# Two attentions begun under the last down products of the feed-forward ahead of them, tokens by halves, and the second layer's spread values in a new place

## Chip, cores and metric

One Trainium2 chip, one of its cores. The time is device microseconds of one execution. PE is TensorE, DVE is VectorE, ACT is ScalarE, POOL is GpSimd, SP is the engine whose queue issues nearly all DMAs.

## What is computed

Four layers over x (4 batches x 256 tokens x 256), each a cross attention to a context of 4 x 64 rows. x is handled as 8 tiles of 128 tokens, q = 0 to 7; all arithmetic is fp32 (the feed-forward products are split in two fp32r parts).

```python
# layer 0 ("L0"): attention over tokens and context, RMS norm, feed-forward
x = x + gelu(rmsnorm(attn0(ctx, x) @ out_w + out_b + x) @ mlp_w1 + b1) @ mlp_w2 + b2
# layer 1 ("L1", second attention): 32 query heads of 8, 8 key heads, 64 keys
x = layernorm(softmax(q k^T / sqrt(8) + mask) v @ Wo + bo + x) * gamma + beta
# layer 2 ("L2"): two cross attentions of 16 heads x 128 with a bias key, then a feed-forward
x = x + cross(ln(x)); x = x + cross(ln(x)); x = x + gelu(ln(x) @ w_fc1 + b) @ w_fc2 + b
# layer 3 ("L3", last attention): 16 heads of 16, 64 keys; then a feed-forward
h = x + softmax(q k^T / 4, masked) v @ cproj_w + cproj_b;  x = h + gelu(ln(h) @ fc_w + b) @ proj_w + b
```

(q of layer 3 comes from ln(x).)

## The kernel before

Each engine has its own program, written out by hand; engines meet at semaphores only, and each runs its instructions strictly in order. So what stands ahead in a queue is always done first, and a wait holds everything behind it.

PSUM is used as rings. `wide` has three tiles of 1024 columns; `take_wide` takes the one free longest among those allowed and waits until its last reader has drained it. Scores take tiles 0 and 1 (`SCORES`), turned probabilities tile 2 (`TURNS`). `narrow` has two tiles of 512 columns, taken in turn, which down products, attended values and projections share.

**Feed-forward** (`mlp`, n = 0, 1, 2). Tokens go by halves of 512. PE: `up(half, fp)`, four of 12 products each, with `down(q)` for two token tiles (48 products each) after them; the order is up(0,0..3), up(1,0), down(0), down(2), up(1,1..3), down(4), down(6). ACT applies the gelu to each `up` tile, DVE splits it in two parts (`hidden`). After a `down`, DVE adds it to the residual (`add_residual`).

**Second attention** (`base["1"]`, 16 units, two per token tile). After the feed-forward PE turns all of x (`turn("x1T")`), makes all queries (`queries`), and then loops over steps: scores of unit step+3, turn of the probabilities of unit step, values of step-1, projection. DVE before its loop widens `mask3` and spreads `v1` in 16 copies into `vpad1` in `region`, which POOL has zeroed after the last down product. In the loop DVE does in step s `middle(s)` (sums and reciprocal) and `front(s+2)` (scores times scale plus mask, row maximum, its negative); ACT copies the turned probabilities of s and takes the exponentials of s+2; POOL does `normalize(s)` and `shift(s+2)` (12 of 16 heads), and for even steps an `add_row`. The last two units (`LATE`) are normalized on DVE. POOL's two `multiply_wq` (each two 128x1024 products for layer 2, on weights that SP loads once down product 7 is there) stand ahead of its loop. A token tile's projection is added by DVE and its statistics taken (`stream_norm`), and POOL takes the power for the norm (`rstd_of`).

**Last attention** (`base["3"]`, 8 units, one per token tile). The same loop, with norm 5 ahead of it (`norm_turn(5)`, `queries(3, ...)`) and norm 6 behind it for the last feed-forward. PE has spare products against idleness (`idle_products`) ahead of it and within.

`mlp(2)` may begin its first `up` when DVE has split the first half of the input (`x_parts(2, 0)`) and the first two weight parts (`weights_low`).

## Time and profile before

| | us |
|---|---|
| median of 3 runs | 750.37 |
| the 3 runs | 742.66, 752.0, 750.37 |
| the profiled execution, by the clock of the runs | 744.77 |
| its span, first to last instruction | 743.0 |
| PE busy, DVE, ACT, POOL | 676.0, 487.4, 362.9, 311.9 |

In the profile, the second attention with what leads up to it lies from 198.8 us (second half of the first feed-forward) to 310.6 (first product of layer 2), the last attention from 600.3 to 690.1 (first product of the last feed-forward). Busy times are sums over the span and overlap one another. Rows give start and duration in us; in brackets stands the idle time of the engine ahead of a row, and the work that ended it.

### The profile page before, as it was taken

What the parts mean: (1) busy time and instruction counts of PE and PEld (TensorE: products, weight loads), DVE (VectorE), ACT (ScalarE), POOL (GpSimd) and SP (SyncE); (2) the same over time, 40 slices, a digit from 0 to 9 for tenths busy, and PEclk for the clock granted to TensorE, in tenths of its full rate; (3) what the DMA queues carried; (4) which work ended last, traced back from release to release, by engine and by line L of the source; (5) the groups of instructions that cost most, each with busy time, mean ns of one, the idle gap of its engine ahead of it and who ended that gap; (6) DMA issues with size and microseconds to landing.
All of it is one profiled execution on the core that took longest, in us unless ns stands there. A gap on an engine that the chain in (4) does not pass through costs nothing.

```text
span 743.0 us, 11768 instructions
## 1 busy us (share of the span) xinstructions
PE 676.0 (91%) x4312; PEld 480.8 (65%) x4312; DVE 487.4 (66%) x848; ACT 362.9 (49%) x963; POOL 311.9 (42%) x306
## 2 busy tenths in 40 slices
PE   8789999898998887699999999999998999987898
PEld 7555556466983554567746877764776897455698
DVE  4356568757359999856555774436587774698544
ACT  2144444437344777555656535746651422585311
POOL 5034264534017999375135556004356223483100
PEclk9788999999999999999999999999999999998999
DMA  7955675000015000072420002230000003000000
GB/s 201 252 157 159 152 208 139 2 30 1 1 50 178 1 0 3 0 228 86 143 84 1 2 1 85 86 115 0 1 0 1 1 2 113 1 1 1 0 29 30
DMA packets 41010, 47.24 MB, mean 64 GB/s; under 512 B 5793, under 2 KB 35066, under 8 KB 40954
## 3 DMA queue, kind: packets, MB, share of 16 engines
q1 hardware_dynamic: 39784, 45.47, 20.9%
q10 hardware_dynamic: 1170, 1.02, 0.6%
q8 instruction: 35, 0.57, 0.3%
q14 instruction: 21, 0.17, 0.1%
HBM read 38.24 MB, written 8.13 MB: 62 GB/s over the span
## 4 chain that ended last, share of the span: by engine, by line
PE 62%; DVE 24%; ACT 5%; issue 3%; POOL 3%; DMA 2%; ACTq 0%; SPq 0%; DVEq 0%; POOLq 0%
PE narrow_ps L537 9%; PE wide_ps L518 8%; PE wide_ps L890 7%; PE narrow_ps L912 6%; PE wide_ps L832 5%; PE narrow_ps L720 5%; PE wide_ps L873 4%; DVE mx L1488 3%; DVE scoresb L1484 3%; PE wide_ps L570 3%; PE wide_ps L860 3%; DVE sums L1508 2%; PE wide_ps L656 2%; DVE mx L1570 2%; DVE region L1643 2%
## 5 line engine op out<-in xcount | busy, mean ns | idle before, releaser
L1768 POOL TENSOR_TENSOR rstd<-veps,mhalf 128x1 f32<-128x1 f32 x56 | 33.2, 594 | 163.4 <-DVE veps L1412 157.2
L1792 POOL TENSOR_TENSOR probs<-scoresb,rcp 128x1024 f32<-128x1024 f32 x36 | 70.2, 1950 | 26.9 <-DVE rcp L1513 26.8
L1111 ACT ACTIVATE probsT<-wide_ps 128x1024 f32<-128x1024 f32 x40 | 41.1, 1027 | 63.5 <-PE wide_ps L570 63.4
L537 PE MATMUL narrow_ps<-wstream_r,hidden 128*128 128x256 f32 x576 | 70.9, 284 | 0.3 <-DVE xB L1440 0.3
L537 PEld LDWEIGHTS narrow_ps<-wstream_r,hidden 128*128 128x128 f32 x576 | 70.4, 191 | 1.1 <-DVE xB L1440 0.5
L518 PE MATMUL wide_ps<-xq_r,wstream_r 128*128 128x512 f32 x192 | 63.7, 415 | 3.2 <-DVE xq_r L1452 3.2
L1570 DVE TENSOR_REDUCE mx<-wide_ps 128x2 f32<-128x640 f32 x64 | 49.5, 817 | 22.5 <-PE wide_ps L656 22.4
L570 PEld LDWEIGHTS wide_ps<-ident,probs 128*128 128x128 f32 x320 | 36.5, 143 | 42.3 <-issue 39.7
L570 PE MATMUL wide_ps<-ident,probs 128*128 128x128 f32 x320 | 43.1, 278 | 20.6 <-POOL probs L1792 16.3
L832 PE MATMUL wide_ps<-scoresb_r,probs_r 128*128 128x256 f32 x256 | 54.2, 295 | 6.5 <-DVE wstream_r L1624 4.2
L890 PE MATMUL wide_ps<-region,actT 128*128 128x512 f32 x128 | 57.3, 595 | 1.4 <-ACT scoresb L1250 1.4
L912 PE MATMUL narrow_ps<-region,probsT 128*128 128x256 f32 x256 | 57.7, 379 | 0.0
L1168 ACT ACTIVATE scoresb<-wide_ps,col 128x512 f32<-128x512 f32 x48 | 30.4, 685 | 55.0 <-PE wide_ps L518 54.7
L1764 POOL TENSOR_TENSOR xB<-xB,rows 128x256 f32<-128x256 f32 x40 | 30.3, 765 | 54.4 <-DVE rows L1695 53.8
L832 PEld LDWEIGHTS wide_ps<-scoresb_r,probs_r 128*128 128x128 f32 x256 | 41.6, 189 | 17.1 <-issue 10.5
L912 PEld LDWEIGHTS narrow_ps<-region,probsT 128*128 128x128 f32 x256 | 47.5, 190 | 5.8
L1624 DVE TENSOR_TENSOR wstream_r<-wstream,probs_r 128x256 fp32r<-128x256 f32 x64 | 30.7, 523 | 30.3 <-ACT probs_r L1323 30.3
L1781 POOL TENSOR_TENSOR scoresb<-scoresb,mx 128x768 f32<-128x768 f32 x24 | 36.8, 1535 | 26.5 <-DVE negmx L1489 26.4
L518 PEld LDWEIGHTS wide_ps<-xq_r,wstream_r 128*128 128x128 f32 x192 | 37.5, 199 | 12.9 <-DVE xq_r L1452 4.4
L1250 ACT ACTIVATE scoresb<-wide_ps,negmx 128x64 f32<-128x64 f32 x128 | 39.3, 336 | 12.6 <-DVE negmx L1499 12.5
L1440 DVE TENSOR_TENSOR xB<-narrow_ps,xB 128x256 f32<-128x256 f32 x48 | 20.1, 419 | 34.5 <-PE narrow_ps L537 23.6
L890 PEld LDWEIGHTS wide_ps<-region,actT 128*128 128x128 f32 x128 | 23.8, 190 | 28.9 <-issue 23.9
(198 smaller groups left out, 1591.0 us busy)
## 6 DMA issues: line engine op xcount, KB each, us to landing
wstream<-in_L_xattn_wk SPq DMA_DIRECT2D x8, 512.0 KB, 3.9
wstream<-in_L_xattn_wv SPq DMA_DIRECT2D x8, 512.0 KB, 5.2
wstream<-in_L_xattn_wo SPq DMA_DIRECT2D x8, 512.0 KB, 3.9
qrow<-qscratch SPq DMA_DIRECT2D x16, 192.0 KB
xq<-in_wqT SPq DMA_DIRECT2D x6, 512.0 KB, 4.9
kscratch<-kparts SPq DMA_DIRECT2D x8, 320.0 KB, 2.5
qscratch<-qparts SPq DMA_DIRECT2D x8, 256.0 KB, 3.1
wstream<-in_L_xattn_mlp_w SPq DMA_DIRECT2D x4, 512.0 KB, 4.3
```

The lines of the kernel that those rows point to most:

```text
L518: m = mm(ps[:, j * 512:(j + 1) * 512], w1[pw][:, kc, f * P:(f + 1) * P], xparts[px][:, kc, half * 512:(half + 1) * 512], start=kc == 0 and ...
L537: m = mm(ps[:, 0:D], hidden[:, ph, f, qoff((q + i) % 4)], w2[pw][:, f, :], start=f == 0 and part == 0, stop=f == NF - 1 and part == 2)
L570: m = nc.tensor.transpose(ps[:, j * P:(j + 1) * P], probs[:, u % 2, j * P:(j + 1) * P], ident[:])
L720: m = mm(ps[32 * j:32 * j + 32, o:o + S], lhs, rhs, start=k in (0, 5), stop=k in (4, 7))
L832: last = mm(ps[:, m * 256:(m + 1) * 256], w[:, m, kc, :], cparts[:, part, kc, :], start=kc == 0 and i == 0, stop=kc == NC - 1 and i == 2)
L890: m = mm(ps[:, g * 512:(g + 1) * 512], actT[:, c, qoff(q)], G[:, c, 8 * g:8 * g + 8, b * T:(b + 1) * T], start=c == 0, stop=c == NC - 1)
L912: m = mm(ps[:, 0:D], probsT[:, u % 2, r * P:(r + 1) * P], VW[:, q // 2, r, :], start=r == 0, stop=r == 7)
L1111: nc.scalar.activation(dst, src, ACT.Identity, **kw).then_inc(ring.drained[ring.slot(key)], 1)
L1250: ins = nc.scalar.activation(scoresb[:, u % 3, h * T:(h + 1) * T], wide_ps[:, wide.slot(key), h * T:(h + 1) * T], ACT.Exp, scale=SCALE2, b ...
L1570: v.tensor_reduce(mx0[:, half % 2, qh, pl:pl + 3:2], ps[:, :, 0:KEYS0], AX, ALU.max).then_inc(wide.drained[wide.slot(key)], 1)
L1781: g.tensor_tensor(s3[:, DIRECT:], s3[:, DIRECT:], mx[:, u % 3, DIRECT:].unsqueeze(2).broadcast_to([P, 16 - DIRECT, T]), ALU.subtract).then ...
L1792: g.tensor_tensor(probs[:, u % 2, :].rearrange("p (h k) -> p h k", h=16), s3, rcp[:, u % 3, :].unsqueeze(2).broadcast_to([P, 16, T]), ALU. ...
```

## The change

1. **Second attention by halves.** PE turns tokens 0 to 3 behind up(1,2) and makes their queries behind up(1,3) (`early1`), both in wide tile 2. `attend1` then runs the loop with `down(4)` in step -2 and `down(6)` in step 1, the turn of tokens 4 to 7 in step 2 and their queries in step 3, in tile 2 between the turned probabilities. ACT follows with the same places (`turned`, `queries_half`). DVE adds products 4 and 5 in step -1, 6 and 7 in step 1.
2. **Spread values rehoused.** `vpad1` moves from `region` to four 512-column pieces of small tiles that are free by then; POOL zeroes them once the values are there, and DVE makes the mask and the 16 copies in fours between its splits of the second half (`early1`).
3. **POOL.** The two `multiply_wq` move into the loop, behind `shift` in steps 9 and 11.
4. **Last attention by halves.** All four engines have a written-out order (`attend3`): four units of the first half among down(4) and down(6), then norm 5 and queries of the second half, norm 6 of the first half, `x_parts(2, 0)` already ahead of `middle3(4)`, and units 4 to 7.
5. The `idle_products` ahead of and within both attentions go; the three ahead of each later feed-forward stay.

The diff, cut to its core:

```diff
-        vpad1 = region[:, 0:2048].rearrange("p (b r n) -> p b r n", b=B, r=16)
+        vpad1_mem = [wkrep[:].rearrange("p a b n -> p (a b n)"), v_w3[:].rearrange("p c n -> p (c n)")] + [
+            ctxD[:].rearrange("p c b a k -> p (c b a k)")[:, i * 512:(i + 1) * 512] for i in range(2)]
+        vpad1 = [x.rearrange("p (r n) -> p r n", r=16) for x in vpad1_mem]
...
# PE
+            def queries_half(layer, w, half, among):
+                ps, filled = take_wide(("q", layer, half), 2, among)
+                for c in range(NC):
+                    for kc in range(NC):
+                        m = mm(ps[:, c * 512:(c + 1) * 512], w[:, kc, c * P:(c + 1) * P],
+                               actT[:, kc, half * 512:(half + 1) * 512], start=kc == 0, stop=kc == NC - 1)
+                m.then_inc(filled, 1)
...
                 for fp in range(1, NF // 2):
                     up(1, fp)
+                    if early:
+                        early(fp)
+                if rest:
+                    rest(down)
+                    return
                 for q in range(NQ // 2, NQ, 2):
                     down(q)
...
-                if u in (base["1"], base["3"]):
-                    idle_products(ps, 3)
...
-            turn("x1T", xA, lambda q: pe.wait_ge(*narrow.empty(("down", 0, q))))
-            pe.wait_ge(load["w1"], 32)
-            queries(1, q_w1, "x1T")
...
+            def early1(fp):
+                if fp == 2:
+                    tokens1(0)
+                if fp == 3:
+                    queries1(0)
+
+            def attend1(down):
+                n1 = len(units1)
+                for step in range(-3, n1 + 2):
+                    if step + 3 < n1:
+                        scores1(step + 3)
+                    if 0 <= step < n1:
+                        turn_probs(base["1"] + step)
+                    if 0 <= step - 1 < n1:
+                        values1(step - 1)
+                    if step - 2 >= 0 and units1[step - 2][1] == 1:
+                        q = units1[step - 2][0]
+                        project(1, q, out_w1, [("ao", 1, q, 0), ("ao", 1, q, 1)])
+                    if step == -2:
+                        down(4)
+                    if step == 1:
+                        down(6)
+                    if step == 2:
+                        tokens1(1)
+                    if step == 3:
+                        queries1(1)
+
+            mlp(0, 0, last_projections0, early1, attend1)
...
+            def attend3(down):
+                scores3(0)
+                scores3(1)
+                down(4)
+                scores3(2)
+                turn3(0)
+                scores3(3)
+                turn3(1)
+                values3(0)
+                down(6)
+                values3(1)
+                turn3(2)
+                project3(0)
+                values3(2)
+                turn3(3)
+                project3(1)
+                values3(3)
+                project3(2)
+                norm_turn(5, (1,), SCORES)
+                project3(3)
+                pe.wait_ge(*wide.empty((("ln", 5), 1)))
+                queries_half(3, w3[0], 1, TURNS)
+                scores3(4)
+                scores3(5)
+                norm_turn(6, (0,), TURNS)
+                scores3(6)
+                turn3(4)
+                scores3(7)
+                turn3(5)
+                values3(4)
+                turn3(6)
+                values3(5)
+                project3(4)
+                turn3(7)
...
# ACT
+            mlp(1, ACT.Gelu, "L2_b_fc1", (4, "L2_ln_mlp_scale", "L2_ln_mlp_offset"), early3)
+            exp3(0)
+            exp3(1)
+            turned3(0)
+            exp3(2)
+            turned3(1)
+            attended3(0)
+            exp3(3)
...
+            norm_turned(5, "L3_ln1_w", "L3_ln1_b", (1,))
+            queries_half(3, "L3_q_b", 1)
+            norm_turned(6, "L3_ln2_w", "L3_ln2_b", (0,))
+            exp3(4)
+            exp3(5)
+            turned3(4)
+            exp3(6)
+            weights_high2(0)
...
# DVE
+            def early1(fp):
+                if fp == 0:
+                    dve.wait_ge(load["masks"], 32)
+                    link(v.tensor_scalar(mask3[:].rearrange("p b k -> p (b k)"), mask3i, 0, NEG3, ALU.is_equal, ALU.mult))
+                    dve.wait_ge(*wide.empty(("v", 1)))
+                    dve.wait_ge(vzero, 3)
+                b = fp
                 for c in range(NC):
                     for i in range(2):
-                        dst = diagonal(region, b * 512 + c * 256 + 8 * i, [(64, 4), (48, 2), (1, 8)])
+                        dst = diagonal(vpad1_mem[b], c * 256 + 8 * i, [(64, 4), (48, 2), (1, 8)])
...
+                    stream_norm(1, q, done1(step - 1), ("proj", 1, q), xA, 2)
+                    if step == -1:
+                        for q in (4, 5):
+                            add_residual(("down", 0, q), xA, q, 1)
+                    if step == 1:
+                        for q in (6, 7):
+                            add_residual(("down", 0, q), xA, q, 1)
...
+            def attend3():
+                front3(0)
+                front3(1)
+                middle3(0)
+                middle3(1)
+                residual5(4)
+                residual5(5)
+                front3(2)
+                front3(3)
+                middle3(2)
+                residual5(6)
+                residual5(7)
+                middle3(3)
+                norm(5, 7)
+                for q in range(4):
+                    residual6(q)
+                norm(6, 3)
+                front3(4)
+                front3(5)
+                x_parts(2, 0, [wide.empty((("ln", 6), 0))])
+                middle3(4)
+                front3(6)
+                middle3(5)
+                front3(7)
+                weights_low(2, 0)
+                middle3(6)
+                residual6(4)
+                middle3(7)
...
# POOL
-            pool.wait_ge(*narrow.full(("down", 0, NQ - 1)))
-            g.memset(region[:, 0:2048], 0.0).then_inc(vzero, 1)
-            for n in range(2):
-                multiply_wq(n)
-            pool.wait_ge(*wide.full(("x1T", 1)))
+            pool.wait_ge(*wide.full(("v", 1)))
+            for b in range(B):
+                ins = g.memset(vpad1_mem[b], 0.0)
+            ins.then_inc(vzero, 1)
+            pool.wait_ge(*wide.full(("x1T", 0)))
...
             def rows_between1(step):
+                if step == NQ:
+                    pool.wait_ge(*wide.full(("x1T", 1)))
                 if 0 <= step < 2 * NQ and step % 2 == 0:
                     add_row(step // 2, xA, xA, "L1_bo")
+                if step in (9, 11):
+                    multiply_wq(step // 2 - 4)
...
+            rows5(3)
+            shift3(0)
+            shift3(1)
+            normalize3(0)
+            normalize3(1)
+            rstd_of(5, 4)
+            rstd_of(5, 5)
+            shift3(2)
+            shift3(3)
+            normalize3(2)
+            rstd_of(5, 6)
+            rstd_of(5, 7)
+            normalize3(3)
+            for q in range(4):
+                rstd_of(6, q)
+            for q in range(4, NQ):
+                rows5(q)
+            shift3(4)
+            shift3(5)
```

## Rows read from the trace of the kernel before

**Rows 1.** The page: the chain that ended last, by engine.

```profile
PE 62%; DVE 24%; ACT 5%; issue 3%; POOL 3%; DMA 2%; ACTq 0%; SPq 0%; DVEq 0%; POOLq 0%
```

**Rows 2.** Windows: span, busy of PE, PEld, DVE, ACT, POOL, then clock.

```profile
260.00:280.00 20.00, 17.00 (x124) 9.69 (x122) 19.33 (x32) 15.65 (x55) 18.11 (x14) 1.00 0.00 0
```

**Rows 3.** Groups by line, 200 to 330 us: busy us, mean ns, idle.

```profile
L789 PE MATMUL wide_ps<-region,xq 128*128 128x512 f32 x64 | 30.8, 606 | 2.9 <-DVE scoresb L1484 1.5 <-ACT xq L1111 1.4
L1792 POOL TENSOR_TENSOR probs<-scoresb,rcp 128x1024 f32<-128x1024 f32 x14 | 26.6, 1903 | 0.0
L1781 POOL TENSOR_TENSOR scoresb<-scoresb,mx 128x768 f32<-128x768 f32 x16 | 24.0, 1503 | 9.5 <-DVE negmx L1489 9.4
...
L1488 DVE TENSOR_REDUCE mx<-scoresb 128x16 f32<-128x1024 f32 x16 | 19.5, 1220 | 0.6
L1484 DVE SCALAR_TENSOR_TENSOR scoresb<-wide_ps,mask 128x1024 f32<-128x1024 f32 x16 | 18.7, 1168 | 0.0
...
L1111 ACT ACTIVATE probsT<-wide_ps 128x1024 f32<-128x1024 f32 x16 | 16.4, 1024 | 17.9 <-PE wide_ps L570 17.8
L1508 DVE TENSOR_REDUCE sums<-scoresb 128x12 f32<-128x768 f32 x16 | 15.1, 946 | 0.8 <-ACT scoresb L1239 0.8
...
L1805 POOL TENSOR_TENSOR wprod<-wstream,rows 128x1024 f32<-128x1024 f32 x2 | 4.8, 2390 | 2.2 <-DMA wstream<-in_wqT 2.2
```

**Rows 4.** DVE in order of time, second attention.

```profile
219.12 1.70 DVE L1617 TENSOR_SCALAR mask<-headbuf 128x256 f32<-128x256 uint8 x1
220.85 11.74 DVE L1643 COPY region<-v 64x64 f32<-64x64 f32 x16
232.63 1.22 DVE L1484 SCALAR_TENSOR_TENSOR scoresb<-wide_ps,mask 128x1024 f32<-128x1024 f32 x1
...
263.80 1.16 DVE L1484 SCALAR_TENSOR_TENSOR scoresb<-wide_ps,mask 128x1024 f32<-128x1024 f32 x1
...
302.05 0.95 DVE L1508 TENSOR_REDUCE sums<-scoresb 128x12 f32<-128x768 f32 x1 [0.16 <-ACT scoresb L1239]
```

**Rows 5.** The 16 copies: shortest, median, longest in ns.

```profile
L1643 DVE COPY region<-v x16: 186/192/2296, 220.9 to 230.4; 64x64 f32<-64x64 f32 x16
```

**Rows 6.** POOL in order of time, 222 to 296 us.

```profile
222.84 2.42 POOL L1805 TENSOR_TENSOR wprod<-wstream,rows 128x1024 f32<-128x1024 f32 x1 [2.17 <-DMA wstream<-in_wqT]
...
281.80 1.90 POOL L1792 TENSOR_TENSOR probs<-scoresb,rcp 128x1024 f32<-128x1024 f32 x1
...
295.79 1.91 POOL L1792 TENSOR_TENSOR probs<-scoresb,rcp 128x1024 f32<-128x1024 f32 x1
```

**Rows 7.** PE in order of time, second attention.

```profile
220.82 7.10 PE L496 MATMUL wide_ps<-actT,wsmall 128*128 128x512 f32 x16 [0.34 <-ACT actT L1111]
...
310.60 0.36 PE L832 MATMUL wide_ps<-scoresb_r,probs_r 128*128 128x256 f32 x1 [0.95 <-DVE wstream_r L1624]
```

**Rows 8.** Chain in order of time: us, length, what.

```profile
198.98 8.19 PE wide_ps L518 x36
207.17 11.59 PE narrow_ps L537 x96
```

**Rows 9.** DVE in order of time, last attention.

```profile
636.51 1.23 DVE L1484 SCALAR_TENSOR_TENSOR scoresb<-wide_ps,mask 128x1024 f32<-128x1024 f32 x1 [10.92 <-PE wide_ps L937]
...
650.65 1.16 DVE L1484 SCALAR_TENSOR_TENSOR scoresb<-wide_ps,mask 128x1024 f32<-128x1024 f32 x1
```

**Rows 10.** PE in order of time, into the last feed-forward.

```profile
690.09 0.73 PE L518 MATMUL wide_ps<-xq_r,wstream_r 128*128 128x512 f32 x2 [1.83 <-DVE xq_r L1452]
691.76 0.50 PE L518 MATMUL wide_ps<-actT_r,wstream_r 128*128 128x512 f32 x1 [0.94 <-DVE actT_r L1454]
```

**Rows 11.** Windows without PE work, and after such: clock before DMA share.

```profile
295.00:297.00 2.00, 0.00 (x0) 0.00 (x0) 1.93 (x4) 2.00 (x10) 2.00 (x3) 1.00 0.02 4
675.00:677.00 2.00, 2.00 (x20) 1.16 (x20) 1.86 (x6) 1.56 (x2) 0.94 (x2) 0.50 0.00 0
693.00:695.00 2.00, 2.00 (x6) 1.52 (x6) 0.00 (x0) 0.00 (x0) 0.00 (x0) 0.50 0.00 0
```

242 lines of the change are left out of this document (144 added, 98 removed).

## Prediction

> **What bounds the kernel now.** I read the page's chain first. It lies 62% on PE and 24% on DVE [rows 1]. So a change of order pays only where PE stands still, and the two attentions are such places. Second view: windows inside the second attention. In 20 us DVE is busy 19.33, POOL 18.11 and PE 17.00 [rows 2]. DVE sets the pace there, but POOL has only a tenth to spare and PE 15%: whatever is put into this loop on POOL or PE finds little room. Third view: the costs of one unit [rows 3]. DVE's `front` is 1.17 + 1.22 + 0.2 = 2.6 us, its `middle` 0.95 + 0.25 = 1.2; POOL's `normalize` is 1.90 and its `shift` 1.50.
>
> Fourth view: DVE in order of time at the entry [rows 4]. Behind the last down product it makes the mask (1.70 us) and 16 copies (11.74 us together), and only at 232.63 its first `front`. Meanwhile it is nearly idle under the down products, which end at 207.17 + 11.59 = 218.8 [rows 8]. In the last attention the first `front` comes at 636.51 after 10.92 us of waiting [rows 9]. These two entries are what the change is after.
>
> **The spread values.** The 16 copies have a median of 0.192 us and a longest of 2.296 [rows 5]. Four were held, each while POOL was in a product of `multiply_wq`, the first of which starts at 222.84 and takes 2.42 [rows 6]. So alone they cost 16 x 0.192 = 3.1 us, not 11.74. In the new place POOL is idle, and DVE needs 1.7 + 3.1 = 4.8 us more between the splits of the second half. I count it as covered: it is through at 212.4, and the first scores come later (below). By the mean of the rows instead (11.7 us) DVE would be free only at 220.5, and the stage 5 us later.
>
> The Trainium skill, "SBUF — State Buffer", section "SBUF: two separate sides", says that VectorE and GpSimd share one port pair as an exclusive lock held for a whole instruction, for VectorE operations in a 2-port mode or with two SBUF inputs. The held copies agree with it: they speak for 3.1 us, and the sum above goes by the copies' median anyway.
>
> **Second attention, the first half.** I follow each queue in its written order, with durations from the rows and 0.1 us for a hand-over. up(1,1..3) from 198.98 with 8.19 [rows 8] and the turn of four tiles (estimate 1.0, half of the 2.0 between the end of the down products and the queries at 220.82 [rows 7, 8]) end at 208.1; the queries of one half are half of 7.10 [rows 7], behind the ACT copy at 208.4, to 212.0; ACT copies them (2 x 0.65, an estimate from 1.02 for 1024 columns [rows 3] with the start of each) to 213.3; the 64 instructions of 16 units' scores are busy 30.8 us [rows 3], so one unit takes 1.9. First `front` at 215.4 instead of 232.63: **a lead of 17.2 us**.
>
> Where it goes:
> - DVE does two fronts to 220.6, then waits for down products 4 and 5. PE started them at 217.1, behind the scores of units 0 and 1, and needs 11.59 / 2 = 5.8: 222.9. Idle 1.7, adds 0.9.
> - middle(0), front(2), middle(1), front(3) to 231.2. Then it waits for product 6. PE's queue has turn(0) and turn(1) ahead, which wait for POOL's two normalizations (226.6, 231.6), so down(6) starts at 233.2; its second narrow tile waits 1 us for ACT's `attended(0)`. Product 6 is there at 239.2. DVE idle **8.1**.
> - The turn and queries of the second half put 1.0 + 3.55 on PE into steps 2 and 3, and both use tile 2, so that turn(3) waits for ACT's copy of the tokens and turn(4) for that of the queries. front(7) waits 2.5 us for its scores, middle(6) 1.3 for its exponentials.
> - Result: front(8) at 262.2 instead of 263.80 [rows 4]. **-1.6 us** is left of 17.2.
>
> **POOL's two `multiply_wq`.** Each is two products of 2.4 us [rows 3, 6], 9.6 together. Before, they lay under DVE's copies and cost only those. Now they stand in the loop at steps 9 and 11. From normalize(10) at 281.80 to normalize(13) at 295.79 [rows 6] POOL has three normalizations, three shifts, two added rows and two powers: 5.7 + 4.5 + 2.6 (the last an estimate, 0.65 for each of the four short ones) = 12.8 in 14.0 us, so 1.2 is free. normalize(13) comes 9.6 - 1.2 = 8.4 late, and through turn(13), ACT's copy and the exponentials of 15 so does middle(15), at 302.05 before [rows 4]. Behind it the queue runs as before to the first product of layer 2, at 310.60 [rows 7]. Behind the waiting queue of POOL stand the shifts too, so DVE, ACT and PE all wait with it. **+8.4**; bounds 4.8 (half of it falls into gaps that the first half's delays opened) and 9.6. SP loads those weights some 20 us later, long ahead of step 9, so that costs nothing. Second attention: -1.6 + 8.4 = **+6.8**.
>
> **Last attention.** By the same working the first `front` is at 616.3 instead of 636.51 [rows 9], a lead of 20.2. It goes thus: the exponentials of 1 hold middle(1) 1.4; the power for norm(5,4) stands behind two normalizations on POOL and holds DVE 1.5, so front(2) comes at 629.5. ACT's order has exp(2) and turned(1) ahead of attended(0), which therefore ends at 636.3, and down(6) on PE, begun at 629.7, stands 4.5 us for its second tile; it ends at 639.9. DVE's middle(3) is through at 643.9, POOL's normalize(3) at 645.9, then one behind the other turn(3), values(3), project(2), the turn of norm 5, its copy, the queries (3.55) and their copy to 657.0, the scores: front(4) at 659.0 instead of 650.65 [rows 9], 8.3 **late**. This is repaid at the other end: norm 6 of the first half and its split are done by 666, so the last project at 690.3 is followed by the three idle products (six instructions at the pace of the scores, 2.7) and the first `up` at once, 693.0 to 695.7. Before, its first product stood at 690.09, then waited for DVE to 691.76 [rows 10] and ran at clock 0.50 in the window at 693 [rows 11], to the same 695.8. **0 us**; bounds -9 (front(4) no later than before) and +5.
>
> **PE's clock.** Without PE work for 2 us at 295 the clock stayed 1.00; in the last attention, after gaps, it was 0.50 at 675, that is 1.2 instead of 2.4 GHz [rows 11]. The change makes such gaps: 4.5 us at down(6), about 6 ahead of turn(4) of the last attention, and those in POOL's stage; the idle products are gone. A stretch of 4 us of work at half clock costs 2. I take **+3** (one or two more than before); bounds 0 and +10.
>
> **Sum.** 6.8 + 0 + 3 = +10 on the profiled execution's own 744.77 (span 743.0 and 1.8 around it): 755. The median of the three runs stands 5.6 above that execution, so 760.4; I say **760**, 1.3% slower. What a measurement of this kernel can tell from no change is about 2%, 15 us.
>
> **The rivals.**
> - *The forecast* (0.45): 753 to 767. For it: POOL's 18.11 of 20.
> - *The slow clock* (0.28): each lengthened gap leaves PE at half clock, and turn, values, project and queries on the path double: +10 and +3 for the ends of the loops, so 6.8 + 13 = +20: 770, up to 780. For it: the 0.50 at 675. Against it: the 1.00 at 295.
> - *POOL's work is swallowed* (0.17). The delays of steps 2 to 6 leave POOL waiting, and with bound 4.8 the second attention ends -1.6 + 4.8 = +3; with +0 for the clock and -4 for the last one, 749. Against it: the delays are over by step 8, and POOL's queue can't run ahead of DVE.
> - *The lead stands, faster* (0.10). Place: down(6) in the last attention. If ACT frees the narrow tile in time, PE saves 4.5 there, the adds and everything to the queries follow, and front(4) comes at or before 650.65; that is the point from which it decides. Price -9, and with POOL at +4.8 and no clock loss -1.6 + 4.8 - 9 = -6: 744. To pass 2% most of the 17.2 and 20.2 must stand, 730; I give that 0.04 of it.
>
> The doing is certain enough: nothing removes a step, and the order is written out.
>
> **Range and chances.** 743 (the lead stands) to 776 (most of the slow clock) leaves out some 0.2. Faster than 735.4: 0.04; slower than 765.4: the slow clock and the upper edge of the forecast, 0.34; within: 0.62.
>
> **What the profile would show.** Right: 16 copies of 0.19 us, before 213; first `front` near 215 and 616; DVE idle some 8 us ahead of the add of product 6; POOL without idle from step 9 to normalize(13), middle(15) 7 us later than before; down(6) of the last attention split by a gap of 4 to 5; front(4) near 659 plus what came before. Wrong: POOL idle between the two multiplications, copies of over 1 us, or a second query half that doesn't hold turn(3) and turn(4).

## The result, and the profile after the change

The changed kernel takes 766.2 us (median of three runs; a fourth, of 2515 us, is slow and left out) beside 748.4 for the kernel before on the same chip: ratio 1.0236, 95% interval 1.018 to 1.029, slower by 17.7 us. A ratio is taken over all these runs, so it is near the quotient of the medians and not the same. The profiled execution has a span of 766.0 (own time 767.74), 23.0 above that of before. The forecast was 760 in a range of 743 to 776.

Now the rows that answer to those of before. The chain by engine [rows 1], then two windows [rows 2]: span, busy of PE, PEld, DVE, ACT, POOL, clock.

```profile
PE 65%; DVE 19%; ACT 5%; POOL 5%; issue 3%; DMA 2%; ACTq 0%; SPq 0%; DVEq 0%; POOLq 0%
```

```profile
280.00:300.00 20.00, 13.46 (x92) 8.18 (x92) 17.14 (x24) 9.99 (x33) 19.58 (x12) 0.91 0.00 1
300.00:320.00 20.00, 14.51 (x120) 10.36 (x120) 14.88 (x25) 9.76 (x28) 8.47 (x8) 0.66 0.00 1
```

DVE gave up 5% of the chain, PE took 3% and POOL 2%. In 280 to 300 POOL is busy 19.58 of 20 us (17.89 before). Behind it PE's clock falls to 0.66 of full.

DVE in order of time in the second attention [rows 4], and the copies [rows 5]:

```profile
202.32 0.29 DVE L1757 TENSOR_SCALAR mask<-headbuf 128x256 f32<-128x256 uint8 x1
...
216.58 1.23 DVE L1605 SCALAR_TENSOR_TENSOR scoresb<-wide_ps,mask 128x1024 f32<-128x1024 f32 x1 [3.31 <-PE wide_ps L793]
...
241.08 0.42 DVE L1556 TENSOR_TENSOR xq<-narrow_ps,xq 128x256 f32<-128x256 f32 x1 [8.52 <-PE narrow_ps L546]
...
263.69 1.16 DVE L1605 SCALAR_TENSOR_TENSOR scoresb<-wide_ps,mask 128x1024 f32<-128x1024 f32 x1
...
290.99 1.90 DVE L1610 TENSOR_SCALAR negmx<-mx 128x4 f32<-128x4 f32 x1
...
297.21 2.14 DVE L1610 TENSOR_SCALAR negmx<-mx 128x4 f32<-128x4 f32 x1
...
312.02 0.94 DVE L1629 TENSOR_REDUCE sums<-scoresb 128x12 f32<-128x768 f32 x1
```

```profile
L1765 DVE COPY ctxD<-v x8: 180/190/193, 208.8 to 213.1; 64x64 f32<-64x64 f32 x8
```

The mask takes 0.29 us instead of 1.70 and no copy more than 0.193 (nor do the eight that the row leaves out): with POOL idle nothing holds them. The first `front` comes at 216.58. This execution begins up(1,1) at 199.91 in PE's order of time, the one of before at 198.82 (the 198.98 of [rows 8] is where the chain takes it over), so 1.1 us of every later time is not the change's. The lead is 17.1 us. It goes mostly in the 8.52 of waiting for down product 6, 2.44 at front(7) and 0.98 at middle(6); front(8) is at 263.69, with the offset 1.2 us ahead of before. Then the lead turns: middle(15) comes at 312.02, 8.9 late. POOL and PE [rows 6, 7] show by what:

```profile
281.69 2.40 POOL L1973 TENSOR_TENSOR wprod<-wstream,rows 128x1024 f32<-128x1024 f32 x1
284.17 2.34 POOL L1976 TENSOR_TENSOR wstream<-wstream,rows 128x1024 f32<-128x1024 f32 x1
286.47 1.90 POOL L1960 TENSOR_TENSOR probs<-scoresb,rcp 128x1024 f32<-128x1024 f32 x1
...
294.49 2.41 POOL L1973 TENSOR_TENSOR wprod<-wstream,rows 128x1024 f32<-128x1024 f32 x1
296.98 2.34 POOL L1976 TENSOR_TENSOR wstream<-wstream,rows 128x1024 f32<-128x1024 f32 x1
299.28 1.90 POOL L1960 TENSOR_TENSOR probs<-scoresb,rcp 128x1024 f32<-128x1024 f32 x1
```

```profile
288.51 1.94 PE L582 MATMUL wide_ps<-ident,probs 128*128 128x128 f32 x8 [4.14 <-POOL probs L1960]
...
301.32 1.63 PE L582 MATMUL wide_ps<-ident,probs 128*128 128x128 f32 x8 [3.72 <-POOL probs L1960]
...
322.14 0.36 PE L861 MATMUL wide_ps<-scoresb_r,probs_r 128*128 128x256 f32 x1 [0.95 <-DVE wstream_r L1741]
```

The two pairs of weight products stand in POOL's queue ahead of the normalizations at 286.47 and 299.28, PE waits 4.14 and 3.72 us for these, and a turn of 1.04 us then takes up to 1.94. The first product of layer 2 is at 322.14, 11.5 behind before, 10.4 without the offset.

The last attention, DVE [rows 9] and PE [rows 10]:

```profile
627.97 1.23 DVE L1605 SCALAR_TENSOR_TENSOR scoresb<-wide_ps,mask 128x1024 f32<-128x1024 f32 x1 [3.54 <-PE wide_ps L957]
...
674.77 1.23 DVE L1605 SCALAR_TENSOR_TENSOR scoresb<-wide_ps,mask 128x1024 f32<-128x1024 f32 x1 [3.85 <-PE wide_ps L957]
...
691.34 1.23 DVE L1605 SCALAR_TENSOR_TENSOR scoresb<-wide_ps,mask 128x1024 f32<-128x1024 f32 x1 [3.46 <-PE wide_ps L957]
```

```profile
641.09 2.41 PE L546 MATMUL narrow_ps<-wstream_r,hidden 128*128 128x256 f32 x18
647.60 6.33 PE L546 MATMUL narrow_ps<-wstream_r,hidden 128*128 128x256 f32 x30 [4.11 <-ACT xq L1175]
...
686.32 1.94 PE L582 MATMUL wide_ps<-ident,probs 128*128 128x128 f32 x8 [7.28 <-POOL probs L1960]
688.06 3.24 PE L957 MATMUL wide_ps<-region,xq 128*128 128x512 f32 x4
...
697.70 1.94 PE L582 MATMUL wide_ps<-ident,probs 128*128 128x128 f32 x8 [4.96 <-DVE probs L1639]
...
705.80 1.94 PE L582 MATMUL wide_ps<-ident,probs 128*128 128x128 f32 x8 [3.88 <-DVE probs L1639]
...
713.37 2.74 PE L472 MATMUL wide_ps<-rows,ident 128*128 128x512 f32 x6
715.55 1.02 PE L527 MATMUL wide_ps<-xq_r,wstream_r 128*128 128x512 f32 x2
```

From the offset of 11.54 at layer 2's first product the first `front` is at 616.4 in the time of before, front(4) at 663.2 (before: 650.65). Down product 6 stands for 4.11 us in its middle. Units 4 to 7 start into an empty pipeline: PE waits 7.28, 4.96 and 3.88 us ahead of three turns, each of which takes 1.94, and the scores of unit 7, behind the first of them in PE's queue, 3.24 (1.88 for those of unit 3). Clock in windows [rows 11]:

```profile
646.00:654.00 8.00, 6.40 (x36) 6.27 (x40) 2.76 (x7) 3.59 (x13) 3.38 (x2) 0.57 0.01 2
685.00:690.00 5.00, 3.68 (x11) 2.67 (x12) 2.77 (x5) 1.70 (x6) 4.36 (x3) 0.50 0.00 0
```

Three stretches, read from the timelines, serve as rulers below. **S** is the time from the first `front` of the second attention to the first product of layer 2: 105.6 in the changed kernel (216.58 to 322.14). The kernel before, whose first `front` comes later, counts from the same place, 16.7 behind up(1,1): 111.8 - 16.7 = 95.1. **M** goes on to the turn of norm 4's first half (562.84 before, 574.41 after): 252.2 and 252.3. **L** goes from there to the turn of norm 6's second half, in the last feed-forward: 135.6 before (to 698.48), 147.0 after (to 721.42). So 1.1 + 10.4 + 0 + 11.4 = 22.9 of the 23.0. Kernels with the same code in a stretch agree within 1.0 us in S, 0.2 in M and 0.6 in L, except where PE's clock came out differently in the profiled executions; up to 2.9 us go that way, and the text says where.

### The profile page after: what moved, and what is told of

It reads as the page before. It is cut to its first block, busy times and chain, and to the rows that moved or that the text cites. A ratio compares the mean times of both kernels' runs of the same rounds, so it can differ in the third digit from the quotient of the medians.

```text
span 766.0 us, 11718 instructions
## 1 busy us (share of the span) xinstructions
PE 681.0 (89%) x4272; PEld 487.2 (64%) x4272; DVE 483.4 (63%) x848; ACT 364.1 (48%) x967; POOL 312.7 (41%) x309
## 4 chain that ended last, share of the span: by engine, by line
PE 65%; DVE 19%; ACT 5%; POOL 5%; issue 3%; DMA 2%; ACTq 0%; SPq 0%; DVEq 0%; POOLq 0%
PE narrow_ps L546 8%; PE wide_ps L527 7%; PE wide_ps L919 6%; PE narrow_ps L941 5%; PE wide_ps L861 5%; PE narrow_ps L732 4%; PE wide_ps L902 4%; PE wide_ps L582 4%; PE wide_ps L889 2%; POOL probs L1960 2%; DVE mx L1609 2%; DVE scoresb L1605 2%; PE wide_ps L668 2%; PE wide_ps L495 2%; PE narrow_ps L575 2%
## 5 line engine op out<-in xcount | busy, mean ns | idle before, releaser
L582 PE MATMUL wide_ps<-ident,probs 128*128 128x128 f32 x320 | 48.9, 303 | 39.5 <-POOL probs L1960 28.7
L582 PEld LDWEIGHTS wide_ps<-ident,probs 128*128 128x128 f32 x320 | 41.5, 156 | 60.0 <-issue 57.7
L546 PE MATMUL narrow_ps<-wstream_r,hidden 128*128 128x256 f32 x576 | 75.3, 293 | 4.1 <-ACT xq L1175 4.1
L546 PEld LDWEIGHTS narrow_ps<-wstream_r,hidden 128*128 128x128 f32 x576 | 73.6, 200 | 6.2 <-ACT xq L1175 4.3
L861 PEld LDWEIGHTS wide_ps<-scoresb_r,probs_r 128*128 128x128 f32 x256 | 41.6, 189 | 17.1 <-issue 10.5
```

What stands on the lines that cost most here:

```text
L546: m = mm(ps[:, 0:D], hidden[:, ph, f, qoff((q + i) % 4)], w2[pw][:, f, :], start=f == 0 and part == 0, stop=f == NF - 1 and part == 2)
L582: m = nc.tensor.transpose(ps[:, j * P:(j + 1) * P], probs[:, u % 2, j * P:(j + 1) * P], ident[:])
L861: last = mm(ps[:, m * 256:(m + 1) * 256], w[:, m, kc, :], cparts[:, part, kc, :], start=kc == 0 and i == 0, stop=kc == NC - 1 and i == 2)
```

## The experiments

Twelve kernels; each ratio is against the kernel before on the same chip.

| kernel | S | M | L | ratio to before, 95% |
|---|---|---|---|---|
| before | 95.1 | 252.2 | 135.6 | 1 |
| changed | 105.6 | 252.3 | 147.0 | 1.0236 (1.018 to 1.029) |
| old_last | 105.0 | 252.2 | 136.0 | 1.0114 (1.008 to 1.015) |
| late_multiply | 102.6 | 254.9 | 146.4 | 1.0277 (1.0245 to 1.031) |
| attended_first | 104.65 | 252.4 | 140.3 | 1.0205 (1.016 to 1.025) |
| idle_back | 102.8 | 252.3 | 141.0 | 1.0173 (1.014 to 1.021) |
| early_down2 | 97.8 | 252.3 | 136.0 | 1.002 (0.999 to 1.005) |
| spread2 | 98.15 | 252.25 | 135.8 | 1.0057 (1.003 to 1.008) |
| split_multiply | 91.1 | 254.3 | 136.8 | 1.000 (0.997 to 1.003) |
| early_down3 | 95.4 | 252.3 | 142.8 | 1.0105 (1.007 to 1.014) |
| stream3 | 95.15 | 252.3 | 129.3 | 0.9906 (0.987 to 0.994) |
| both_streams | 91.1 | 257.2 | 130.6 | 0.9897 (0.986 to 0.993) |
| pieces | 91.15 | 253.4 | 129.0 | 0.9863 (0.9825 to 0.990) |
| split_input_early | 91.15 | 253.4 | 124.4 | 0.9796 (0.976 to 0.983) |

**old_last: which half costs what.** The changed second attention, and on all engines the last one's lines of the kernel before:

```diff
-            mlp(1, 4, None, early3, attend3)
+            mlp(1, 4)
+            norm_turn(5)
+            pe.wait_ge(load["w3"], 32)
+            queries(3, w3[0], ("ln", 5))
 ...
```

> The changed second attention with the last attention as it was before. The two parts add (theory): the second attention costs 11.5 us on the profiled execution (first product of layer 2 at 322.1 instead of 310.6) and the last one 11.4, so this kernel lies 11.5 us above the kernel before, ratio 1.015, and 11.4 below the changed one. Rival: the loss of the last attention comes from what the second one leaves behind (queues, the clock); then it stays with this kernel, at 1.02 to 1.03. Second rival: the second attention alone is worth less than it looks because the stages behind it catch up; then the ratio is 1.00 to 1.01.

Measured 1.0114: 8.5 us of the 17.7 are the second attention's, the other 9 the last one's; S is that of the changed kernel, L that of before. The parts add, and the first rival falls. The second falls too: M is the 252.2 of before, so nothing behind catches up, though the 1.015 of the theory is only the upper edge of what was measured.

**late_multiply: POOL's weight products out of the loop.**

```diff
-                if step in (9, 11):
-                    multiply_wq(step // 2 - 4)
+                if step in (15, 17):
+                    multiply_wq((step - 15) // 2)
 ...
-                    if step == n1 - 1:
-                        query_shift(0)
                     if step == n1 + 1:
                         split_operands(0)
+                        query_shift(0)
```

> The changed kernel with POOL's two weight products moved out of the loop: behind step 15 and step 17 instead of 9 and 11, where POOL idles from 308.0 to 312.2 and from 312.7 to 320.3; the shift of the first four heads' queries is moved behind the split of the operands on DVE. Theory (POOL's 9.6 us stood in the path, and brought the slow clock of 301 to 319 with them): middle(15) of the second attention 8 to 10 us earlier than in the changed kernel (302 to 304 instead of 312.0), PE's clock 1.0 in 300 to 310, the whole 9 to 11 us shorter, ratio to the kernel before 1.016 instead of 1.031 in the profiled spans. Rival (what is lost is lost to the half clock alone): middle(15) 5 us earlier, clock still 0.6 behind 300. Rival (shared port): the products now hold DVE's own two probability products by up to 2.4 us each, and only 5 to 7 us are won.

middle(15) is at 302.58, 86.6 behind the first `front` instead of 95.4: the 8 to 10 us are there. And yet S is only 3.0 shorter, M 2.7 longer and the ratio no better. DVE, POOL and PE of late_multiply in order of time say where it went:

```profile
303.85 2.85 DVE L1639 TENSOR_TENSOR probs<-scoresb,rcp 128x1024 f32<-128x1024 f32 x1
306.62 2.44 DVE L1536 TENSOR_SCALAR xn<-xq,mv,rstd 128x256 f32<-128x256 f32 x1
...
313.42 5.72 DVE L1741 TENSOR_TENSOR wstream_r<-wstream,probs_r 128x256 fp32r<-128x256 f32 x4
```

```profile
303.26 2.36 POOL L1972 TENSOR_TENSOR wprod<-wstream,rows 128x1024 f32<-128x1024 f32 x1
305.70 3.21 POOL L1975 TENSOR_TENSOR wstream<-wstream,rows 128x1024 f32<-128x1024 f32 x1
...
313.15 2.56 POOL L1972 TENSOR_TENSOR wprod<-wstream,rows 128x1024 f32<-128x1024 f32 x1
315.79 2.40 POOL L1975 TENSOR_TENSOR wstream<-wstream,rows 128x1024 f32<-128x1024 f32 x1
```

```profile
318.62 0.55 PE L861 MATMUL wide_ps<-scoresb_r,probs_r 128*128 128x256 f32 x1 [5.25 <-DVE wstream_r L1741]
```

DVE's probability product takes 2.85 instead of 1.23, the norm 2.44 instead of 0.41, and the four splits of layer 2's first operands 5.72 instead of 1.42; each lies beside a product of POOL. The last of them ends at 319.1, behind POOL's pair, which ends at 318.2. PE waits 5.25 us for them and begins layer 2 at a lower clock (0.55 us for the product that took 0.36). So the rival with the port was the right one, and dearer than the 2.4 each that it was given: it met PE's first operands. POOL's share of the loop is shown (8.9 us, with what the clock has in it: the theory wanted 1.0 in 300 to 310, and it was 0.84); the gaps behind the loop are no free place for POOL's products.

**attended_first: the narrow tile freed early.** ACT's order, and PE's with it:

```diff
             turned3(0)
+            attended3(0)
             exp3(2)
             turned3(1)
-            attended3(0)
 ...
                 scores3(3)
+                values3(0)
                 turn3(1)
-                values3(0)
                 down(6)
```

> The changed kernel, but in the last attention ACT copies the attended values of tokens 0 ahead of the exponentials of 2 (PE makes them ahead of the turn of 1), so the narrow tile that down product 6 wants is free early. Theory: PE's wait of 4.1 us between the two halves of down product 6 goes, its 30 instructions run at full clock (3.6 instead of 6.3 us), front(4) comes 4 to 6 us earlier (669 to 671 instead of 674.8) and the whole is 4 to 6 us shorter, ratio to before 1.024. Rival: the chain over POOL's normalize(3) or the power of norm 5 ends as late as before, front(4) gains 0 to 1.5 us, the whole stays at 1.03 (profiled) or 1.024 (median).

front(4) comes 40.8 us behind front(0) instead of 46.8, L is 6.7 shorter in the profile, as the theory has it; in the medians it is 1.0205 beside 1.0236, and these intervals overlap. The stall that was forecast at down product 6 (4.5, measured 4.11) is a cost of some us, not the whole of 11.4.

**idle_back: what the clock alone costs.**

```diff
                 ps, filled = take_wide(("T", u), among=TURNS)
+                idle_products(ps, {base["1"] + 10: 4, base["1"] + 12: 4, base["1"] + 13: 2, base["1"] + 14: 2,
+                                   base["3"] + 4: 7, base["3"] + 6: 5, base["3"] + 7: 4}.get(u, 0))
                 pe.wait_ge(prob_ready, probcount[u + 1])
```

> The changed kernel with idle products of PE (0.9 us each) put into its waits ahead of the turns of units 10, 12, 13, 14 of the second attention (4, 4, 2, 2) and of 4, 6, 7 of the last (7, 5, 4). Theory (the slow clock is a cost of its own): the granted clock in 301 to 319 and in the second half of the last attention is 1.0 instead of 0.5 to 0.76, turns take 1.0 instead of 1.94 us, and the whole is 5 to 8 us shorter: ratio 1.014 to 1.017 against medians. Rival (PE's pace doesn't matter there, DVE and POOL set it): the clock rises and the time stays within 2 us of the changed kernel, ratio 1.02 to 1.03; a little slower if the idle products outlast the waits.

Windows of idle_back, columns as above, clock behind the five busy times:

```profile
300.00:320.00 20.00, 15.58 (x144) 10.34 (x144) 17.78 (x32) 11.51 (x32) 9.01 (x9) 1.00 0.01 2
685.00:690.00 5.00, 4.46 (x18) 1.96 (x11) 3.50 (x5) 4.31 (x13) 4.89 (x4) 1.00 0.00 0
```

The clock is 1.00 where the changed kernel had 0.66 and 0.50. S is 2.8 shorter, L 6.0 (M is the same); the distance from middle(15) to layer 2's first product is 8.55 again, exactly that of before (302.05 to 310.60), where the changed kernel had 10.1. The ratio falls by 0.6%, 4.7 us, its interval overlapping that of the changed kernel by a little. So with the better clock 8.8 of the 23 us of the spans go, 4.7 of the 17.7 of the medians, and not the rest.

Not all of the 8.8 is the idle products' doing. Of the 6.0 in L, 2.1 lie ahead of front(4), where idle_back adds none. Its rest of down product 6, behind the same wait of 4.11 us, took 5.34 us instead of the 6.33 shown above:

```profile
642.98 5.34 PE L546 MATMUL narrow_ps<-wstream_r,hidden 128*128 128x256 f32 x30 [4.11 <-ACT xq L1177]
```

What the idle products stand beside in L, from front(4) on, is 3.9 us shorter (42.7 instead of 46.65).

**early_down2, spread2: the order of the second attention.** On old_last; PE has now `down(6)` in step -1 behind the scores of units 2 and 3, ahead of the first turn:

```diff
+                    if step == -1:
+                        scores1(3)
+                        down(6)
                     if step == 1:
-                        down(6)
-                    if step == 2:
                         tokens1(1)
-                    if step == 3:
+                    if step == 2:
                         queries1(1)
```

> The kernel old_last (changed second attention, last one as before), but in the second attention PE makes down products 6 and 7 ahead of the first turn of probabilities (behind the scores of units 2 and 3) and the turn and queries of the second half one step earlier. Theory (the lead goes because down product 6 stands behind turns 0 and 1, which wait for POOL): DVE's wait ahead of the add of product 6, 8.5 us in the changed kernel, falls to 1 to 3, front(4) comes 5 to 7 us earlier measured from front(0), 20 instead of 26.7 us behind it, and 4 to 6 us of it stand at the end: ratio to before 1.004 to 1.006 where old_last had 1.011. Rival (the tile shared by turns, tokens and queries is the bound): the same time is lost in steps 2 to 6, front(8) stays at 47 to 48 us behind front(0), ratio 1.010 or more.

spread2 adds, on POOL:

```diff
-                if step in (9, 11):
-                    multiply_wq(step // 2 - 4)
+                if 5 <= step < 13:
+                    for k in range(2 * (step - 5), 2 * (step - 4)):
+                        multiply_piece(*divmod(k, 8))
```

> As early_down2, but POOL's two weight products are cut into 16 pieces of one head (0.6 us each), two in each of steps 5 to 12. The shared port says that DVE is then held by at most one short piece, and PE never waits 4 us. Theory: no PE wait of 3.7 or 4.1 us, PE's clock 1.0 in 280 to 320, and POOL's slack of some 2 us in 20 plus the lead takes part of the 9.6: 3 to 5 us less than early_down2, ratio 0.998 to 1.001. Rival (POOL has no slack, the sum of its work counts): the loop is as long as in early_down2, within 1 us, and only the clock is better.

front(4) is 21.8 us behind front(0) instead of 26.75, front(8) 41.6 instead of 47.85, S is 7.2 shorter than in old_last: 1.002, more than the theory had. The lead went where the prediction said, at down product 6 behind turns 0 and 1, and can be had back by order alone (no run parts the move of `down(6)` from that of the turn and queries). spread2 is no shorter (S 98.15), and its ratio is 0.4% above that of early_down2, the intervals overlapping: the 9.6 us of POOL count whole or in pieces, with POOL busy 19.50 and 19.61 of 20 us in the windows 260 to 280 and 280 to 300. The rival was right: my slack of 2 us in 20 is not there once the loop runs at POOL's pace.

**split_multiply: the first pair into a gap of POOL (step 4), the second behind the loop and DVE's splits.** DVE's `query_shift(1)`, which reads the second pair's result, moves behind it. POOL's lines:

```diff
+                    if first == base["1"] and step == 4:
+                        multiply_wq(0)
                     if shifts and step + 2 < n:
                         shift(first + step + 2)
 ...
             attend(base["1"], len(units1), 1, done1, None, rows_between1)
+            pool.wait_ge(kv_split, 2)
+            multiply_wq(1)
```

> As early_down2, but POOL's first pair of weight products stands in step 4, where POOL idles for 3.0 us (246.5 to 249.5) while the second half's scores are late, and the second pair behind the loop and behind DVE's split of the first operands, so that it holds no product of DVE that PE waits for. Theory (the two pairs are still what the loop pays, 8 of the 9.6 us): 3 us of the first and all 4.8 of the second are won, middle(15) comes 80 to 82 us behind front(0) instead of 89.3, the first product of layer 2 90 to 92 behind it instead of 97.8, ratio to before 0.992 to 0.995. Rival (without the products DVE's own work and the ends of the loop bind): 3 to 4 us are won, ratio 0.997 to 0.999. Rival (shared port): the second pair holds DVE's splits for heads 2 and 3 and the first products of layer 2 lose 4 us again, ratio 1.00.

S is 91.1, layer 2 starts 3.9 us ahead of before, as the theory had it; and the ratio is 1.000. The stretches behind give it back. M takes 254.3 instead of 252.2: DVE is held beside POOL's second pair, and PE waits 3.02 us for two splits. So the third rival holds, at 2.1 us and not 4. The rest is the clock, far from POOL's pair. L, whose code is that of before, is 136.8: the first product of the last feed-forward comes 127.2 us into L in both kernels, behind the same waits of DVE's input split (1.83 or 1.85, and 0.94 us), and from there to the end of L split_multiply needs 9.6 us and before 8.4. It makes four pairs of products in 1.05 us each where before has two.

**early_down3, stream3: the order of the last attention.** Both have the second attention of before. early_down3 moves `down(6)` ahead of `turn3(0)`, with the adds, norms and first copies that follow from it. stream3 moves the second half's norm, turn and queries too, and lets units 4 to 7 follow the first four without a break; PE's order in stream3:

```diff
+                down(6)
+                scores3(3)
+                turn3(0)
+                values3(0)
+                norm_turn(5, (1,), SCORES)
+                turn3(1)
+                pe.wait_ge(*wide.empty((("ln", 5), 1)))
+                queries_half(3, w3[0], 1, SCORES)
+                values3(1)
+                project3(0)
+                scores3(4)
 ...
```

PE's order in early_down3:

```diff
                 scores3(2)
+                down(6)
+                scores3(3)
                 turn3(0)
-                scores3(3)
+                values3(0)
                 turn3(1)
-                values3(0)
-                down(6)
 ...
```

> The second attention as before the change; the last attention begins under the last down products as in the change, but down products 6 and 7 come ahead of the first turn, the norm, turn and queries of the second half ahead of the turns of 2 and 3, and the units 4 to 7 stream as in the kernel before. Theory (the change loses its lead in the last attention because the second half's queries wait for the whole first half, not because of the early start): front(4) comes 26 us behind front(0) instead of 46.8, some 8 us earlier than in the kernel before, and 5 to 8 us of it reach the end: ratio to before 0.990 to 0.993. Rival (slow clock): PE runs at half clock behind its waits and 2 to 4 are left, 0.995 to 0.998. Rival (POOL's order: powers behind normalizations): front(4) no more than 2 us earlier than before, ratio 1.00 or above.

> The second attention as before the change, the last attention in the order of the change with one thing moved: down products 6 and 7 come ahead of the first turn of probabilities; the second half's turn and queries still wait for the first half's four units. It stands between the change and stream3 and tells the two moves apart. Theory (both count): front(4) comes 38 to 41 us behind front(0), where the change has 46.8 and stream3 29.0, ratio to before 1.004 to 1.008 (the changed last attention alone is worth +11.4 us, 1.015; stream3 is at 0.991). Rival (down products are all): front(4) at 31 to 33, ratio 0.993 to 0.996. Rival (queries are all): front(4) at 44 or more, ratio 1.012 or more.

DVE's front(0) and front(4) in order of time, first stream3, then early_down3:

```profile
617.47 1.23 DVE L1563 SCALAR_TENSOR_TENSOR scoresb<-wide_ps,mask 128x1024 f32<-128x1024 f32 x1 [3.54 <-PE wide_ps L940]
...
646.47 1.23 DVE L1563 SCALAR_TENSOR_TENSOR scoresb<-wide_ps,mask 128x1024 f32<-128x1024 f32 x1 [2.96 <-PE wide_ps L940]
```

```profile
621.08 1.22 DVE L1581 SCALAR_TENSOR_TENSOR scoresb<-wide_ps,mask 128x1024 f32<-128x1024 f32 x1 [3.54 <-PE wide_ps L940]
...
664.34 1.23 DVE L1581 SCALAR_TENSOR_TENSOR scoresb<-wide_ps,mask 128x1024 f32<-128x1024 f32 x1 [4.00 <-PE wide_ps L940]
```

front(4) is 29.0 us behind front(0) in stream3, 43.3 in early_down3 (theory 38 to 41). The down products' place is worth 4.2 us of L (147.0 to 142.8), the streaming another 13.5 (to 129.3). The ratio of early_down3, 1.0105, lies between its theory (1.004 to 1.008) and the rival for which the queries are all (1.012 or more). The streaming weighs more than the down products' place. stream3 is faster than before by 0.9%. So the early start of the last attention is a gain; the cost was that the second half waits for the whole first half. The streaming is one bundle (the second half's norm and queries, the place of norm 6, POOL's rows between): no run parts its 13.5 us.

**both_streams, pieces, split_input_early: the two together.** both_streams has the second attention of split_multiply and the last one of stream3.

> Both attentions begun early, in the orders of split_multiply and stream3. If the two parts add, the ratio to before is the product of theirs: 0.983 to 0.986 by the first theory of split_multiply and the 0.991 of stream3. Rival (the gains meet in a stage between that has its own clock, such as a weight load or the precomputation of layer 2): 0.988 to 0.991, no better than stream3 alone.

> As both_streams, but POOL's second pair of weight products is cut into eight pieces of one head (0.6 us) and laid between the layer 1 rows that POOL multiplies behind the loop; DVE reads its result one head later. Theory (the shared port: in both_streams the pair held a norm of DVE for 2.50 and two splits for 2.89 where they take 0.41 and 0.75, and PE's first heads of layer 2 waited 3.0 us at one place and fell to half clock): 3 to 4 us are won back, the time from the first product of layer 2 to the first turn of the next norm falls from 257.2 to 253, ratio 0.984 to 0.986. Rival (that stretch is bound by PE and the loads, the holds were covered): no change, 0.989 to 0.990.

```diff
-            pool.wait_ge(kv_split, 2)
-            multiply_wq(1)
 ...
                 g.tensor_tensor(xB[:, q, :], xn[:, q, :], row("L1_beta"), ALU.add).then_inc(x2_ready, 1)
+                if 1 <= q < 5:
+                    multiply_piece(1, 2 * q - 2)
+                    multiply_piece(1, 2 * q - 1)
```

> As pieces, but DVE splits the first half of the last feed-forward's input ahead of the last row of the last attention instead of behind it. Theory (clock): PE doesn't stand 1.85 and 0.94 us ahead of the first up products, which then run at full clock (now 8 us at half), 3 us from the waits and up to 4 from the clock: 4 to 7 us less than pieces, ratio 0.976 to 0.980. Rival (the idle products and PE's own queue end as late as DVE): 1 to 2 us less than pieces, clock as before.

both_streams gives 0.9897, hardly better than stream3: S is 4.0 us better than before, but M takes 257.2 instead of 252.2. DVE of both_streams beside POOL's second pair, in order of time:

```profile
311.44 2.50 DVE L1519 TENSOR_SCALAR xn<-xq,mv,rstd 128x256 f32<-128x256 f32 x1 [0.67 <-POOL rstd L1914]
313.87 2.89 DVE L1724 TENSOR_TENSOR wstream_r<-wstream,probs_r 128x256 fp32r<-128x256 f32 x2
```

split_multiply has the same code in M and took 254.3. PE stands 3.02 us at the same place in both; what differs is its clock behind that wait. First split_multiply, then both_streams, a PE row and a window each:

```profile
314.84 0.36 PE L866 MATMUL wide_ps<-scoresb_r,probs_r 128*128 128x256 f32 x1 [3.02 <-DVE wstream_r L1675]
316.00:321.00 5.00, 5.00 (x43) 3.38 (x42) 2.49 (x4) 2.36 (x5) 4.76 (x8) 1.00 1.07 344
```

```profile
316.91 0.55 PE L862 MATMUL wide_ps<-scoresb_r,probs_r 128*128 128x256 f32 x1 [3.02 <-DVE wstream_r L1724]
316.00:321.00 5.00, 4.09 (x16) 3.74 (x16) 2.56 (x4) 1.15 (x3) 4.76 (x7) 0.50 1.07 361
```

So of the 5.0 us 2.1 go with the holds and 2.9 with the clock behind them. With the pair cut into eight pieces between POOL's rows (pieces) the wait of 3.02 is gone, the clock stays 1.00 and M is 253.4, which is 0.9 less than with the whole pair at full clock. The ratio is 0.9863, its interval overlapping that of both_streams. split_input_early makes one more change:

```diff
                     stream_norm(6, q, done3(step - 1), ("proj", 4, q), xB, 6)
-                x_parts(2, 0, [wide.empty((("ln", 6), 0))])
+                    if step == NQ + 1:
+                        x_parts(2, 0, [wide.empty((("ln", 6), 0))])
```

PE's first products of the last feed-forward in order of time, pieces and then split_input_early:

```profile
681.43 0.73 PE L527 MATMUL wide_ps<-xq_r,wstream_r 128*128 128x512 f32 x2 [1.86 <-DVE xq_r L1551]
683.10 0.79 PE L527 MATMUL wide_ps<-actT_r,wstream_r 128*128 128x512 f32 x1 [0.94 <-DVE actT_r L1553]
683.69 1.05 PE L527 MATMUL wide_ps<-xq_r,wstream_r 128*128 128x512 f32 x2
```

```profile
676.14 1.03 PE L527 MATMUL wide_ps<-xq_r,wstream_r 128*128 128x512 f32 x2
...
677.28 0.63 PE L527 MATMUL wide_ps<-xq_r,wstream_r 128*128 128x512 f32 x2
```

PE waits 1.86 and 0.94 us in pieces and makes the pairs behind it in 1.05 us; without the waits the pairs take 0.63. L falls from 129.0 to 124.4. **This kernel takes 729.1 us beside 746.1: 0.9796 of before, and the fastest of all.** It differs from before by the early starts, the new orders, the places of POOL's products and the idle products that are gone.

## Why the prediction was right, and where it wasn't

*The spread values*: right, 0.19 us each and through at 213.3 (1.1 of it the offset). By the rule that the prediction cites from the Trainium skill ("SBUF — State Buffer", section "SBUF: two separate sides") DVE's operation and POOL's instruction shut each other out. The trace agrees: with POOL idle the mask took 0.29 us, where beside POOL's memset it had 1.70.

*Second attention, first half*: right in mechanism and size, with the measured values in brackets: lead 17.2 (17.1), DVE's wait 8.1 (8.52), front(7) 2.5 (2.44), middle(6) 1.3 (0.98), -1.6 left (-1.2).

*POOL's two `multiply_wq`, +8.4*: right in kind and nearly in size. late_multiply takes 8.9 off middle(15), the clock's part in it. What I did not carry over from the old place to the new one is that POOL holds DVE there too: three `negmx` of 0.17 us took 1.90, 2.14 and 1.64, one beside a weight product (the 2.14), two beside normalizations. What these cost in the loop no run parts from the rest; in late_multiply and split_multiply such holds took much of the gain. Second attention: +6.8 forecast, 10.4 measured, of which 2.8 is the clock.

*Last attention, 0*: wrong, and this is the step that failed. The start (616.3, measured 616.4) and the stall at down product 6 (4.5, measured 4.11) were right. front(4) came 12.6 late instead of 8.3, 2.3 of it because the rest of product 6 ran at half clock (6.33 us for 30 instructions; 4.0 at the pace of the 18 ahead of it). And "repaid at the other end" did not happen: from front(4) to the turn of norm 6's second half the changed kernel needs 46.65, before 47.8, so 1.2 of the 12.6 came back. I had given units 4 to 7 the pace that they have in a full pipeline. But theirs is empty: front(7) waits 3.46 for scores that stand in PE's queue behind turn(4), and this waits for POOL; three turns, values and projects then run at half clock. Measured 11.4 for the stage, clock included, where the prediction had 0. idle_back has 6.0 less, 3.9 where its idle products are and 2.1 by a better clock ahead of them; 5.4 stay at the better clock. stream3 shows that by another order all 11.4 and 6.3 more can be had.

*PE's clock, +3*: too small. idle_back puts it at 2.8 + 6.0 = 8.8 in the profile and 4.7 in the medians, still within the bounds of 0 to 10. The profile's figure is for two executions, and these differ by some us through the clock alone (split_multiply and both_streams: 2.9 in M).

*The sum*: +10 forecast, +23 in the profiled span, +17.7 by the runs. The forecast of 760 is 6 below the median; the range held, and in part by luck: the last attention without the clock (5.4) lies just outside its own bounds (-9 to +5), the clock took 8.8 for 3, and the runs lie less far above before than the profiled execution, for which the sum gave 755 and which took 767.7. The rival with the slow clock gave 770, nearest to the measured time, but for a reason that carries 8.8 of its 13 at most: its number came near because the last attention's order was missed. "The lead stands" had its place right and its price nearly (9 forecast; attended_first, 6.7 in L), but freeing the tile doesn't bring front(4) ahead of before; the order of stream3 does.

What stays open: why the changed kernel lies 23.0 above before in the spans and 17.7 by the runs (they go from 758.7 to 767.7, and the profiled one is the longest), and why PE's clock falls behind a wait in one execution and not behind the same wait in another.

## What to carry to other kernels

A start that is pulled forward is worth what the next stage in order can use: look for what stands in each queue behind the pulled work, and move the long producer (here the down products and the second half's queries) ahead of anything that waits for another engine. Splitting a pipelined loop into two halves fills it twice; let the second half stream into the first. Work moved on POOL is to be placed by two things, POOL's gaps and what DVE does at that time.

## What the runs showed of the hardware

- While POOL works on two SBUF operands, some operations of DVE stand until POOL's instruction ends, however small they are: a `negmx` of 4 columns (0.17 us) that began at 290.99 took 1.90, to 292.89, and POOL's normalization ended at 292.86; the one at 297.21 ended at 299.35, POOL's product at 299.32. Others went on beside POOL's product at 294.49: `front` from PSUM took its 1.16 us, the maxima 1.22, the reciprocal 0.25. The Trainium skill ("SBUF — State Buffer", section "SBUF: two separate sides") has the port pair of the two engines as an exclusive lock, kept for a whole instruction, and the trace agrees; that an operation of four columns waits in full I had not expected.
- It goes both ways: POOL's shift of 1.47 us took 2.37 at 694.10, beside a DVE split of two SBUF operands that began at 693.93.

```profile
694.10 2.37 POOL L1949 TENSOR_TENSOR scoresb<-scoresb,mx 128x768 f32<-128x768 f32 x1 [3.95 <-DVE negmx L1610]
```

- PE's granted clock was 0.50 in 685 to 690, behind a stretch in which PE had stood 7.28 us; with idle products in that wait it was 1.00. It is dear at a start: ahead of the last feed-forward two waits of 1.86 and 0.94 us, and the lower clock behind them, cost 4.6 us of L (pieces against split_input_early).
- The same code and the same wait need not give the same clock. Behind a wait of 3.02 us it was 1.00 in split_multiply and 0.50 in both_streams, 2.9 us of M. Behind one of 4.11 us the same 30 products took 6.33 us in the changed kernel and 5.34 in idle_back. So what is ascribed to the clock from one profiled execution needs a second.
